# Last three phases of a small transformer tower in one program, with work moved between engines

**Profile.** One profiled execution on the slowest core, in us unless ns is written; L12 is line 12 of the kernel. 1 busy time (PEld: TensorE's weight loads), 2 busy tenths in 40 slices (PEclk: granted clock), 3 DMA queues, 4 the chain that ended last, 5 costly groups with the idle time before them and its releaser, 6 DMA issues. The chain is left out here.

```text
span 1983.9 us, 36760 instructions
## 1 busy us (share of the span) xinstructions
PE 1755.9 (89%) x11491; PEld 1311.3 (66%) x11506; DVE 1345.0 (68%) x4599; ACT 1227.9 (62%) x3350; POOL 469.1 (24%) x738
## 2 busy tenths in 40 slices
PE   6999999999999999959999799999996756887665
PEld 4788888888888888736666466777673235775443
DVE  5566666666666666524322388888886986998996
ACT  3565555555665555512322399898986775774997
POOL 6222222221222222120000233433330002332122
PEclk9999999999999999979999999999998987998887
DMA  8200000000000000060000000000000000000000
GB/s 206 27 1 1 0 1 0 1 0 1 0 1 0 1 0 0 1 224 1 0 1 0 1 2 0 0 0 0 0 0 1 1 1 0 1 1 1 22 33 32
DMA packets 17211, 27.93 MB, mean 14 GB/s; under 512 B 3024, under 2 KB 13904, under 8 KB 16720
## 3 DMA queue, kind: packets, MB, share of 16 engines
q1 hardware_dynamic: 15568, 22.53, 3.3%
q0 software_dynamic: 1536, 4.20, 1.6%
HBM read 22.52 MB, written 4.19 MB: 13 GB/s over the span
## 5 line engine op out<-in xcount | busy, mean ns | idle before, releaser
L505 ACT ACTIVATE t_pr<-t_sm,t_nmx 128x256 f32<-128x256 f32 x512 | 253.2, 496 | 88.9 <-DVE t_nmx L366 88.9
L366 DVE CUSTOM_DVE_ANT_0 t_sm<-t_ring,t_mask 128x256 f32<-128x256 f32 x512 | 181.5, 420 | 149.7 <-issue 99.5
L258 PE MATMUL t_ring<-t_xT,t_wqk 128*128 128x256 f32 x1024 | 233.5, 381 | 0.7 <-ACT t_xT L522 0.7
L514 ACT ACTIVATE t_at<-t_ring,t_bv 128x256 f32<-128x256 f32 x128 | 53.7, 471 | 255.1 <-PE t_ring L303 255.1
L258 PEld LDWEIGHTS t_ring<-t_xT,t_wqk 128*128 128x128 f32 x1024 | 190.9, 191 | 24.8 <-ACT t_xT L522 1.1
L899 ACT ACTIVATE m_hid<-m_psH,m_bias 128x512 f32<-128x512 f32 x64 | 44.0, 687 | 176.6 <-PE m_psH L821 176.6
L383 DVE TENSOR_SCALAR t_pr<-t_pr,t_rsu 128x256 f32<-128x256 f32 x512 | 147.0, 351 | 4.5
L1579 ACT ACTIVATE r_pr<-r_sm,r_nmx 128x256 f32<-128x256 f32 x256 | 130.4, 509 | 14.3 <-DVE r_nmx L1453 14.3
L821 PE MATMUL m_psH<-m_xT,m_w 128*128 128x512 f32 x256 | 123.6, 607 | 8.4 <-ACT m_xT L891 8.4
L528 ACT ACTIVATE t_pT<-t_ring 128x512 f32<-128x512 f32 x256 | 129.3, 581 | 0.0
L278 PE MATMUL t_ring<-t_qk 64*128 64x256 f32 x1024 | 128.1, 389 | 0.8 <-DVE t_qk L375 0.8
(11 more groups left out here) (290 smaller groups left out, 4021.4 us busy)
## 6 DMA issues: line engine op xcount, KB each, us to landing
out_dram<-b_res SPq DMA_DIRECT2D x16, 256.0 KB, 2.1
m_w<-in_mlp_W_dram SPq DMA_DIRECT2D x2, 1024.0 KB, 6.3
m_braw<-in_ter_w_dram SPq DMA_DIRECT2D x2, 1024.0 KB, 14.0
t_tokb<-in_tok_x_dram SPq DMA_DIRECT2D x1, 1920.0 KB
t_wqk<-in_tok_Wq_dram SPq DMA_DIRECT2D x4, 256.0 KB, 4.4
t_wqk<-in_tok_Wk_dram SPq DMA_DIRECT2D x4, 256.0 KB, 5.3
t_wv<-in_tok_Wv_dram SPq DMA_DIRECT2D x4, 256.0 KB, 6.3
t_wo<-in_tok_Wo_dram SPq DMA_DIRECT2D x1, 1024.0 KB
```

What stands on the lines that cost most here:

```text
L258: m = pe.matmul(out[:, j * T:(j + 1) * T], wqk[:, u, j, k, i * P:(i + 1) * P], xT[:, k, :], start=(k == 0), stop=(k == KB - 1))
L366: m = dve.tensor_tensor_reduce(sm[:, i, j, :], ps_in[:, t * T:(t + 1) * T], mask[:, par, t, :], -1.0, UNSET, ALU.add, ALU.min, nmx[:, i, j ...
L505: m = nc.scalar.activation(pr[:, par, i, j, :], sm[:, i, j, :], ACT.Exp, bias=nmx[:, i, j:j + 1], scale=-1.0, accum_out=su[:, i, j:j + 1])
```

**Old kernel.**

- median of 3 runs: 1988.08 us (1986.75 to 1988.84)
- the profiled execution: time, span: 1985.8 us, 1983.9 us
- mean granted TensorE clock: 0.964
- TensorE matmul, VectorE, ScalarE, GpSimd busy: 89%, 68%, 62%, 24% of the span
- quantised MLP: some 1500 to 1644 us of the trace
- last block: some 1645 to 1984 us of the trace

**Computes.**

```python
def quantised_ffn(x):                       # L0_ffn, on a layer norm of h
    xq = fake_quant(x, sigmoid(clip_x) * max(abs(x)) / 127)      # one scale for the whole tensor
    h = silu(xq @ quant(w_gate).T) * (xq @ quant(w_up).T)        # 704 hidden channels
    h = fake_quant(h, sigmoid(clip_down) * max(abs(h)) / 127)    # again one scale
    return h @ quant(w_down).T

def recurrence(x):                          # L1_attn, on a layer norm of h
    xk, xv, xr = (x * mix + shifted(x) * (1 - mix) for mix in mixes)
    k, v, r = xk @ Wk.T, xv @ Wv.T, xr @ Wr.T
    state_t = k_t * v_t + exp(decay) * state_(t-1)
    o_t = r_t * (first * k_t * v_t + state_t)
    return (layernorm(o) * ln_g + ln_b) @ Wo.T

def ternary_ffn(x):                         # L1_ffn, on a layer norm of h
    def bitlinear(x, w, b):
        xn = rmsnorm(x)
        s = 127 / max(abs(xn), axis=-1)     # one scale per row
        return (round(xn * s) / s) @ ternary(w).T + b
    return bitlinear(gelu(bitlinear(x, w1, b1)), w2, b2)         # 1024 hidden channels
```

**Change tried.** The two halves of the quantised MLP and the last block become one program in one block, without barriers between them, with the PSUM banks laid out for all three. The recurrence's leading turns -4 to -1 run inside the second half: on VectorE behind groups 2, 3, 5 and 7, on TensorE and ScalarE at the last groups. In the recurrence the residual add becomes an identity product that accumulates in the same PSUM bank, and ScalarE copies the sum to H. In the ternary MLP the first bias goes into the product too, as three bfloat16 parts per row scale, GELU reads PSUM with the scale, the row scales behind it are made by GpSimd, and VectorE applies them. One of the two row scalings ahead of the first product goes to ScalarE. The bias is prepared by VectorE in the earlier token MLP. The ternary MLP's turns begin one turn earlier beside the recurrence.

```diff
-def quantised_mlp(nc, sem, H, k):
+def quantised_mlp(nc, sem, ctx, H, k, banks):
...
+                if g > 4:
+                    recur(g - 8)
...
+            nc.scalar.activation(warm[:, :], mean[:, 0:1], ACT.Gelu)
...
+                if g in (6, 7):
+                    recur(g - 10)
             integers(GROUPS - 1)
+            recur(-2)
+            recur(-1)
...
-                        for t in range(GT):
-                            i = dve.tensor_tensor(scaled[:, t, :], psD[:, g % 2, t, :], drow2[:, :], ALU.mult)
-                        i.then_inc(sc_done, 1)
+                d = drow2[:, :]
+                each = bass.AP(tensor=d.tensor, offset=d.offset, ap=[d.ap[0], [0, GT], d.ap[1]])
+                dve.tensor_tensor(scaled[:, :, :], psD[:, g % 2, :, :], each, ALU.mult).then_inc(sc_done, 1)
...
                 residual(g)
+                if g in (2, 3, 5, 7):
+                    recur({2: -4, 3: -3, 5: -2, 7: -1}[g])
...
             for t in range(NT):
+                pe.matmul(psY[:, t, :], ident[:, :], H[:, b * NT + t, :], start=True, stop=False)
                 for kb in range(KB):
                     m = pe.matmul(psY[:, t, :], oT[:, kb, t * P:(t + 1) * P], wo[:, kb, :],
-                                  start=(kb == 0), stop=(kb == KB - 1))
+                                  start=False, stop=(kb == KB - 1))
...
+        def summed(b):
+            act.wait_ge(y_done, b + 1)
+            nc.scalar.activation(H[:, b * NT:(b + 1) * NT, :], psY[:, :, :], ACT.Copy).then_inc(res, 1)
...
             staged(key_evac, b + 1)
+            staged(summed, b - 2)
             staged(affine, b - 1)
...
-        def residual(b):
-            dve.wait_ge(y_done, b + 1)
-            dve.tensor_tensor(H[:, b * NT:(b + 1) * NT, :], psY[:, :, :], H[:, b * NT:(b + 1) * NT, :], ALU.add
-                              ).then_inc(res, 1)
...
             staged(scan, b)
-            staged(residual, b - 2)
             staged(survey, b - 2)
             staged(out_stats, b)
             staged(stats, b + 4)
             staged(mixes, b + 2)
-            staged(peaks, b - 3)
+            staged(peaks, b - 4)
...
-    PARTS = ((0, 3 * U // 4), (3 * U // 4, U))
+    PARTS = ((0, 10), (10, U))
...
+    def split_scales(eng, part):
+
+        c = slice(PARTS[part][0] * NT, PARTS[part][1] * NT)
+        chain = Chain(eng, s_chain, part, 5)
+        eng.wait_ge(inv_ready, part + 1)
+        for i in range(3):
+            chain.link(eng.tensor_scalar(parts[:, i, c], inv[:, c], 1.0, None, ALU.mult))
+            if i < 2:
+                chain.link(eng.tensor_tensor(inv[:, c], inv[:, c], parts[:, i, c], ALU.subtract))
...
+        def h_scales(u):
+
+            pool.wait_ge(am2_ready, u + 1)
+            pool.wait_ge(rs2_ready, u + 1)
+            c = Chain(pool, c2_chain, u, 3)
+            c.link(pool.tensor_tensor(sc2[:, :], am2[:, u % 2, :], rs2[:, :], ALU.mult))
+            c.link(pool.tensor_scalar(sc2[:, :], sc2[:, :], EPS, 1.0 / QMAX, ALU.max, ALU.mult))
+            c.link(pool.tensor_tensor(isc2[:, :], sc2[:, :], minus[:, :], ALU.pow))
+            c.close()
+            need(pool, h_used, u)
+            pool.tensor_tensor(fac2[:, :], isc2[:, :], rs2[:, :], ALU.mult).then_inc(fac2_ready, 1)
+            pool.tensor_scalar(deq2[:, u * NT:(u + 1) * NT], sc2[:, :], wmean[:, 1:2], None, ALU.mult).then_inc(deq2_ready, 1)
+
         def turn(u):
+            if u == 3:
+                split_scales(pool, 1)
+            staged(h_root, u + 1)
+            staged(h_scales, u + 1)
             staged(finish, u - 1)
-            staged(h_root, u + 1)
...
                     for kb in range(KB):
-                        m = pe.matmul(psH[:, t, c * 512:(c + 1) * 512], xT[:, kb, t * P:(t + 1) * P],
-                                      w1[:, kb, c * 512:(c + 1) * 512], start=(kb == 0), stop=(kb == KB - 1))
-            m.then_inc(up_done, 1)
+                        pe.matmul(out, xT[:, kb * T + t * P:kb * T + (t + 1) * P], w1[:, kb, c * 512:(c + 1) * 512],
+                                  start=(kb == 0), stop=False)
+                    m = pe.matmul(out, xT[rows, KB * T:KB * T + P], b1[rows, c * 512:(c + 1) * 512], start=False, stop=True)
+                m.then_inc(up_done, 1)
...
+        def scaled_rows(u):
+
+            act.wait_ge(scales_ready, 1 if u < PARTS[0][1] else 2)
+            need(act, xi_ready, u)
+            c = u * NT
+            nc.scalar.activation(xf[:, 0, :], H[:, c, :], ACT.Identity, bias=nmf[:, c:c + 1], scale=fac[:, c:c + 1]
+                                 ).then_inc(xf_act, 1)
...
-                m = nc.scalar.activation(h[:, u % 2, t, :], y[:, t, :], ACT.Gelu)
-            m.then_inc(h_ready, 1)
+                c = u * NT + t
+                act.wait_ge(up_done, c + 1)
+                nc.scalar.activation(h[:, u % 2, t, :], psH[:, t, :], ACT.Gelu, scale=deq[:, c:c + 1]).then_inc(h_ready, 1)
...
-        def h_scaled(u):
-
-            act.wait_ge(fac2_ready, u + 1)
-            need(act, hi_ready, u)
-            for t in range(NT):
-                m = nc.scalar.activation(hf[:, t, :], h[:, u % 2, t, :], ACT.Identity, bias=magic[:, :],
-                                         scale=fac2[:, t:t + 1])
-            m.then_inc(h_used, 1)
...
         def turn(u):
+            staged(ht_evac, u - 1)
             staged(xt_evac, u + 2)
-            staged(ht_evac, u - 1)
             staged(gelu, u + 1)
-            staged(h_scaled, u)
+            staged(scaled_rows, u + 3)
             staged(squares, u + 1)
...
-        def biased(u):
-            dve.wait_ge(up_done, u + 1)
-            need(dve, h_ready, u)
-            for t in range(NT):
-                c = u * NT + t
-                m = dve.scalar_tensor_tensor(y[:, t, :], psH[:, t, :], deq[:, c:c + 1], b1[:, :], ALU.mult, ALU.add)
-            m.then_inc(y_ready, 1)
...
         def h_integers(u):
+            dve.wait_ge(fac2_ready, u + 1)
+            need(dve, hi_ready, u)
+            for t in range(NT):
+                m = dve.tensor_scalar(hf[:, t, :], h[:, u % 2, t, :], fac2[:, t:t + 1], MAGIC, ALU.mult, ALU.add)
+            m.then_inc(h_used, 1)
             dve.wait_ge(h_used, u + 1)
             need(dve, ht_done, u)
             dve.tensor_scalar(hi[:, :, :], hf[:, :, :], -MAGIC, None, ALU.add).then_inc(hi_ready, 1)
...
         def turn(u):
-            staged(biased, u + 1)
-            staged(h_scales, u)
+            staged(h_integers, u)
+            staged(h_limits, u + 1)
             staged(quantise, u + 3)
-            staged(h_limits, u + 1)
-            staged(h_integers, u)
             staged(finish, u - 1)
...
-def last_block(nc, sem, H, out, k):
+def last_phases(nc, sem, H, out, k):
...
-            for b in range(-AHEAD, B + BEHIND):
+            for b in range(B + BEHIND):
                 recur(b)
-                if at_lead is not None and b == B + BEHIND - LEAD:
-                    at_lead()
+                if at_seam is not None and b == SEAM:
+                    at_seam()
                 if at_end is not None and b == B + BEHIND - 1:
                     at_end()
-                if b >= B + BEHIND - LEAD:
-                    think(b - B - 2)
-            for u in range(1, B + 1):
+                if b >= SEAM:
+                    think(b - SEAM - 3)
+            for u in range(B + BEHIND - SEAM - 3, B + 1):
                 think(u)
...
-        phase(quantised_mlp, H, k)
-        phase(last_block, H, out, k)
+        phase(last_phases, H, out, k)
```

More of the change, by code:

```diff
@@ L1043, in ternary_weights, with ternary_bias @@
                                       ).then_inc(rest_ready, 1)
+                def ternary_bias():
+                    c = Chain(dve, b_chain, 0, 0)
+                    for half in range(2):
+                        dve.tensor_reduce(pick[:, half, :], ident[:, half * 64:half * 64 + 9].rearrange("p (i j) -> p j i", j=3),
+                                          AX.X, ALU.add)
+                    c.link(dve.tensor_scalar(b1s[:, 0, :], b1[:, :], 1.0, None, ALU.mult))
+                    dve.tensor_tensor(pick[:, 0, :], pick[:, 0, :], pick[:, 1, :], ALU.add)
+                    for part in range(2):
+                        c.link(dve.tensor_tensor(b1[:, :], b1[:, :], b1s[:, part, :], ALU.subtract))
+                        c.link(dve.tensor_scalar(b1s[:, part + 1, :], b1[:, :], 1.0, None, ALU.mult))
+                    c.link(dve.tensor_scalar(k["b1"][:, :], b1s[:, 0, :], pick[:, 0, 0:1], None, ALU.mult))
+                    for part in range(1, 3):
+                        c.link(dve.scalar_tensor_tensor(k["b1"][:, :], b1s[:, part, :], pick[:, 0, part:part + 1], k["b1"][:, :],
+                                                        ALU.mult, ALU.add))
                 def group(g, first, final):
@@ new lines, in quantised_mlp @@
+    ones = sb("ones", [P, P], F32)
+    peak = sb("peak", [P, 1], F32)
+    warm = sb("warm", [P, 1], F32)
+    drow2 = sb("drow2", [P, D], F32)
```

(253 more changed lines are left out.)

379 lines of the change are left out of this document (93 added, 286 removed).

**After the run.** New time over old: 0.9842, so faster.

The changed kernel took 1955.31 us, median of 4 runs (1954.12 to 1956.14), against 1987.41 us of the kernel before. The ratio is 0.9842, 95% interval 0.9829 to 0.9854: 32 us less, inside the forecast range and 1.7 us from the forecast itself. The profiled executions have spans of 1953.0 and 1983.9 us.

What follows compares the result with a forecast made beforehand. It took the first seam's prologue, VectorE in the recurrence, and waits with VectorE and ScalarE full in the ternary units as limits. Savings of 11, 4, 5 and 13 us sum to 33, shaded to 31: 1957 us, range 1942 to 1973.

Steps and rivals of the forecast that it cites:

- The first seam, forecast 11 us: Where quantised MLP meets recurrence: some 18 us of prologue, run almost alone, mostly disappears into the down projection; 11 us saved.
- VectorE's statistics and mixes: At the first seam: roughly 9 us of VectorE work still to be done among the down projection's last groups, partly in idle time.
- The recurrence, forecast 4 us: Steady turns of 10.0 us, limited by VectorE: moving the residual add to TensorE saves 0.3 us a turn, 4 us in all.
- let waits eat half: In recurrence turns: VectorE and TensorE both then stand near 9.4 us, so waits eat part, leaving 0.3 us a turn.
- The second seam, forecast 5 us: Where the recurrence meets the ternary MLP: earlier overlap of the two programs may give 5 us.
- The ternary units, forecast 7.9 us and 13 us in all: Ternary MLP: units fall from 8.73 to 7.9 us, 0.8 less each, 13 us over 16 units.
- GpSimd's chain from the root to the row scale: In ternary units: root-and-scale chain, some 3 us behind the squares, adds waits to engine sums of about 7.5 us.
- The relief of VectorE and ScalarE: In ternary units: both engines, full before, lose passes and scalings, so their sums fall to about 7.5 us.
- VectorE's new multiplication: In ternary units: VectorE takes over the multiplication that ScalarE did in 1226 ns each.
- The four terms: Savings at first seam, recurrence, second seam and ternary units: 11, 4, 5 and 13 us, summing to 33 us.
- the ternary term: Ternary units' share of the forecast saving: 0.8 us a unit, 13 us over 16 units.

**Why the prediction was right, and which step of it was wrong.**

The kernel got 32 us shorter (1987.41 to 1955.31 us) and the forecast of 1957 us held. The largest single cause that a run isolates is the overlap at the first seam: the recurrence's prologue, its leading turns, runs inside the quantised MLP's down projection. With the prologue alone put behind it the kernel took 1965.70 us, 8.9 us more by the ratios. Beside it stand the ternary units, 8.73 to 8.21 us each (8.3 us in the traces), the recurrence's residual (4.2 us by a run that put it back on VectorE) and the earlier start of the ternary MLP (3.8 us by a run that delayed it by a turn).

**The first seam, forecast 11 us, was right.** The trace has 11.4 us less between the maximum for the second scale and the first key-value product. The reason given was right too: VectorE's statistics and mixes cost something where they went, 4.5 us on the down projection compared with the run that kept them behind it (50.8 against 46.3 us to the last update of H), and saved 13.5 us behind it (3.2 against 16.7 us). The removed barrier was a small part: without any barrier, but with the prologue in its old place, the way from the last update to the product still took 16.7 of 17.9 us.

**The recurrence, forecast 4 us, was mis-sized in one step.** The forecast let waits eat half of what VectorE was relieved of, because TensorE would be as full, and took 0.3 us a turn. Waits ate next to nothing. TensorE ran at 49.57 of 50 us and a turn fell by 0.56 us, nearly the whole residual add (0.61 us). With the add back on VectorE turns were 10.0 us again and the way to the first ternary eviction 4.8 us longer. The stretch of the recurrence alone shows 4.2 us, and that it met the forecast is luck: the ternary MLP's earlier start puts work of the ternary MLP into the last turn, which grew from 6.7 to 9.9 us and is 6.3 us when the start is a turn later.

**The second seam, forecast 5 us from the earlier start, is 3.7 us by the run that undid it.** With the overlap one turn later the kernel took 1959.87 us, and the first ternary eviction came 3.7 us later behind the first key-value product. Recurrence and second seam together are 8.8 us shorter (180.42 to 171.62 us), where 9 were forecast; the 4.8 and 3.7 us of the two runs make up nearly all of it.

**The ternary units, forecast 7.9 us and 13 us in all, were 8.21 and 8.3 us, and this step failed.** It named GpSimd's chain from the root to the row scale as what would add waits. With both powers of that chain made products, 1 us shorter, a unit stayed at 8.21 us and the kernel took 1953.92 us, not told apart from the changed one. What closes the unit is a ring of two engines that the forecast did not look for: ScalarE's eviction of the turned integers 1.9 us, TensorE's down product 1.9, up product with bias 3.3, transposes 1.0, and then the next eviction. The forecast counted each engine's sum and found TensorE far from full, which it is, 40.91 of 50 us; but TensorE's order makes it wait for the eviction while ScalarE waits for it. Four new products with the bias stand on this ring. With them left out the kernel took 1947.68 us and single units 6.9 us. The mean unit then was 8.0, and with GpSimd's chain shortened as well it was 7.5 and the kernel took 1941.53 us: the chain of the forecast is a limit behind the ring, beside a lower granted clock of TensorE.

The relief of VectorE and ScalarE as the source of the 8.3 us was read from the traces (48.42 and 49.16 of 50 us busy before, 45.38 and 42.96 after) and not undone by a run. VectorE's new multiplication takes the 1.2 to 1.3 us that ScalarE took for it, as the forecast assumed. On such passes the Trainium skill, "VectorE: DVE Perf Modes", section "The perf-mode tier table", has the double rate for fp32 tensor_scalar in SBUF, 1227 ns for 2048 elements. The trace has exactly that for the pass that adds a constant (1227 ns), but the multiplication by a scale per row takes 1275 ns for 1024 elements, so here the measurement decides.

The four terms came to 28.5 us instead of 33. Of the rest of the 30.9 us between the traces, 1.4 lie between the end of the attention and the maximum for the second scale, which was not taken apart, and 1.4 ahead of that, within the spread of the runs; a shift of 1.5 us stands already in the token MLP and says nothing of the change. The forecast had also shaded its sum from 33 to 31 us. So that the total came within 1.7 us is in part luck: the ternary term was 4.7 us too large, and the shading and stretches outside the four terms made up for it.

**What to carry to other kernels.**

When a loop has no full engine, look for a ring: follow one result from engine to engine until it comes back to the first instruction, and add up everything that program order puts in between. Work added to an engine with idle time lengthens the loop if it lies there (8.21 us with the bias products, 6.9 in the shortest units without), but taking it away pays only down to the next limit (8.0 on average). The barrier was cheap here, 2.4 us at most of the seam's 11.4; what was dear was the pipeline's filling behind it, and that was won by putting the next phase's first stages inside the last one's loop. Two engines just under full at the same turn length need not disturb each other: in the recurrence TensorE was busy 49.6 and VectorE 48.7 of 50 us.

**What was not expected of the hardware.**

The products that add the ternary MLP's first bias use 64 rows and stand between products of 128 rows. Here their weight loads did not run ahead of the product before. The timeline of TensorE in the kernel after:

```profile
1858.05 0.09 PEld L2371 LDWEIGHTS j_early<-k_b,b_xT 64*128 64x128 bf16 x1 [0.42 <-issue]
1858.05 0.39 PE L2371 MATMUL j_early<-k_b,b_xT 64*128 64x512 bf16 x1
1858.37 0.11 PEld L2369 LDWEIGHTS j_early<-k_w,b_xT 128*128 128x128 bf16 x2 [0.23 <-issue]
1858.37 0.60 PE L2369 MATMUL j_early<-k_w,b_xT 128*128 128x512 bf16 x2
```

Both weight loads around it wait, and the up product's 12 matmuls run from 1857.53 to 1861.01 us, 3.5 us. With the bias products left out its 8 stand in this row of TensorE's timeline:

```profile
1858.70 1.89 PE L2369 MATMUL j_early<-k_w,b_xT 128*128 128x512 bf16 x8
```

So a bias product costs (3.5 - 1.9) / 4 = 0.40 us, where one of the eight costs 0.24; by the shortest units, 8.21 against 6.92 us, it is 0.32. The Trainium skill, "TensorE: Matmul & The Clock Gate", Part 3, "The mechanism", says that a weight load overlaps matmuls in flight only where the row groups differ. The 64-row loads, whose rows lie inside those of their neighbours, agree. Loads of 128 rows between equal ones ran on here without such waits; the same section also lets a load run ahead when it goes to the background weight buffer, which would fit them, but no run here shows that this is the reason.

The added products raised the granted clock. In the window from 1850 to 1900 us, in the ternary units, it was 0.90 before, with TensorE 32.73 us busy, and 1.00 after, the level of 2.4 GHz throughout, with 40.91; without the bias products it was 0.91 with 35.72, so part of the stretch ran at 1.2 GHz. There every third unit took 9.0 us, and its down product 3.5 us instead of 1.9. So the bias products gave back a part of what they cost on the ring; an estimate from these rows is 1.6 us in every third unit.

GpSimd's small operations stretched here while VectorE was in a long pass. In the rows of the first seam above, an operation on 128x2 elements takes 1.63 us and ends 0.1 us behind VectorE's pass on 128x3072 elements; the same operation took 0.22 us in the kernel before, with VectorE idle:

```profile
1646.07 0.22 POOL L1950 TENSOR_SCALAR l_rs<-l_mv 128x2 f32<-128x2 f32 x1 [1.03 <-DVE l_mv L2114]
```
